# Hops and products of the pair matrix as straight programs, two 64-wide blocks to a PSUM bank

## The diff under test

The loops over column blocks become straight programs with constant addresses. Where the features are 64 wide, two column blocks (2 x 192 of 512 columns) share a PSUM bank, so that one signal, one wait and one series of VectorE instructions serve two blocks; a round is then 13 spans instead of 25 blocks. At width 128 a span stays one block. In the hops GpSimd's lots stay 5 scatters to a signal, with 13 signals a hop as before; in the products a lot is 5 (64 wide) or 3 (128 wide). VectorE's per-block helpers take a range of blocks. `HOP_LOTS = (20, 18)` names the numbers that stood there.

```diff
-    def product(self, before, out, rest, parts, after, batches, keep=(), unrolled=False):
+    def product(self, before, out, rest, parts, after, batches, keep=()):
+        each = 2 if w == D else 1
+        spans = [(b, min(each, NB - b)) for b in range(0, NB, each)]
...
-                    with l.loop((k + 1) * per - done) as i:
-                        for s in range(2):
-                            l.eng.wait_ge(free[s], i + done)
-                            l.eng.sem_inc(l.sink, 1)
-                            column(s, i * (2 * P) + (done * 2 + s) * P)
...
+                for n, (b0, c) in enumerate(spans):
...
+                    if n >= 2:
+                        e.wait_ge(free, n - 1)
+                        e.sem_inc(l.sink, 1)
+                    for k in range(c):
+                        first, last = (b0 + k) * P, min((b0 + k + 1) * P, PW)
+                        for b in range(NB):
...
+                            ins = e.matmul(ps[n % 2][0:last - first, k * 3 * w:(k + 1) * 3 * w], self.m[:, b, first:last],
                                            parts[:, b, :], start=b == 0, stop=b == NB - 1)
+                    ins.then_inc(full, 1)
...
+                for n, (b0, c) in enumerate(spans):
+                    rows = min(P, PW - b0 * P)
+                    l.eng.wait_ge(full, n + 1)
+                    l.eng.tensor_reduce(out[0:rows, b0:b0 + c, :], ps[n % 2][0:rows, 0:c * 3 * w].rearrange("p (b c f) -> p b f c", c=3, f=w),
+                                        AX.X, ALU.add).then_inc(l.sem, l.add(1))
                     l.eng.wait_ge(l.sem, l.done())
-                    l.eng.sem_inc(free[s], 1)
-                    after(l, b)
+                    l.eng.sem_inc(free, 1)
+                    after(l, b0, c)
...
-                place_batches(l, self.K, *batches, full[0], (BATCH * batches[1] + NB // 2) // (NB // 2 + 1))
+                place_batches(l, self.K, *batches, full, -(-BATCH * batches[1] // len(spans)))
...
     def hops(self, x, count, deg, finish):
+        spans = [(b, min(2, NB - b)) for b in range(0, NB, 2)]
+        first_lot, lots = HOP_LOTS
...
+                for hop in range(count):
+                    for n, (b0, c) in enumerate(spans):
+                        g = hop * len(spans) + n
+                        if g >= 2:
+                            e.wait_ge(free, g - 1)
+                            e.sem_inc(l.sink, 1)
+                        for k in range(c):
+                            first, last = (b0 + k) * P, min((b0 + k + 1) * P, PW)
+                            for b in range(NB):
+                                if n + k == 0 and b % (2 if hop else few) == 0:
+                                    e.wait_ge(ready, hop * NB + min(b + (2 if hop else few), NB))
                                     e.sem_inc(l.sink, 1)
+                                ins = e.matmul(ps[g % 2][0:last - first, k * 3 * D:(k + 1) * 3 * D], self.m[:, b, first:last],
+                                               parts[hop % 2][:, b, :], start=b == 0, stop=b == NB - 1)
+                        ins.then_inc(full, 1)
...
-                place_batches(l, self.K, 20, 18, full[0], 5, (held, held_in))
+                place_batches(l, self.K, first_lot, lots, full, 5, (held, held_in))
```

More of the change, by code:

```diff
@@ L41 @@
 HELD_BUILD = 17
+HOP_LOTS = (20, 18)
 BIG = 3.0e38
@@ L949, in product @@
             ps = [st.enter_context(nc.psum_tensor(fresh(f"aggps{s}"), [P, 512], F32)) for s in range(2)]
[L950 to L953, removed]
+            ready, full, free, kept = sem("x_ready"), sem("aggfull"), sem("aggfree"), sem("aggkept")
             def tensor(l):
[L956 to L961, removed]
-                            l.eng.sem_inc(l.sink, 1)
-                        ins = l.eng.matmul(ps[s][:, 0:3 * w], self.m[:, b, bass.ds(at, P)],
-                                           parts[:, b, :], start=b == 0, stop=b == NB - 1)
[L965 to L970, removed]
-                        for s in range(2):
-                            column(s, s * P, first=s == 0)
-                    done = k * per + (k == 0)
-                    with l.loop((k + 1) * per - done) as i:
-                        for s in range(2):
-                            l.eng.wait_ge(free[s], i + done)
-                            l.eng.sem_inc(l.sink, 1)
-                            column(s, i * (2 * P) + (done * 2 + s) * P)
[L979 to L984, removed]
@@ new lines, in tensor @@
+                e = l.eng
+                for n, (b0, c) in enumerate(spans):
+                    if self.stored:
+                        for k, (c0, c1) in enumerate(self.columns):
+                            if c0 == b0 * P:
+                                e.wait_ge(self.loaded[k], 16)
+                                e.sem_inc(l.sink, 1)
[5 more added lines that the diff above has]
+                        for b in range(NB):
+                            if n + k == 0 and b % few == 0:
+                                e.wait_ge(ready, b // few + 1)
+                                e.sem_inc(l.sink, 1)
+                            ins = e.matmul(ps[n % 2][0:last - first, k * 3 * w:(k + 1) * 3 * w], self.m[:, b, first:last],
+                                           parts[:, b, :], start=b == 0, stop=b == NB - 1)
+                    ins.then_inc(full, 1)
@@ L992, in vector @@
                 l.eng.memset(out[:, NB - 1, :], 0.0).then_inc(l.sem, l.add(1))
-                def drain(s, b, rows=P):
-                    l.eng.tensor_reduce(one_block(out, b)[0:rows, :], ps[s][0:rows, 0:3 * w].rearrange("p (c f) -> p f c", c=3),
-                                             AX.X, ALU.add).then_inc(l.sem, l.add(1))
-                    l.eng.wait_ge(l.sem, l.done())
-                    l.eng.sem_inc(free[s], 1)
-                    after(l, b)
[L1000 to L1010, removed]
+                for n, (b0, c) in enumerate(spans):
[3 more added lines that the diff above has]
+                                        AX.X, ALU.add).then_inc(l.sem, l.add(1))
+                    l.eng.wait_ge(l.sem, l.done())
+                    l.eng.sem_inc(free, 1)
+                    after(l, b0, c)
                 l.eng.wait_ge(l.sem, l.done())
@@ L1038, in hops @@
             z, rest = (sb(n, [P, few, D], F32) for n in ("hop_z", "hop_rest"))
[L1039 to L1043, removed]
+            ready, kept, full, free = (sem(n) for n in ("hop_ready", "pairs_kept", "hop_full", "hop_free"))
@@ L1045, in tensor @@
+            held, held_in = sb("held_beside_hops", [P, lots, 2, BATCH], I32), sem("held_in_hops")
             def tensor(l):
                 e = l.eng
[L1048 to L1051, removed]
-                            e.sem_inc(l.sink, 1)
-                        ins = e.matmul(ps[s][:, 0:3 * D], self.m[:, b, bass.ds(at, P)], parts[hop % 2][:, b, :], start=b == 0, stop=b == NB - 1)
-                    ins.then_inc(full[s], 1)
@@ L1096, in split, with drain @@
                     v.wait_ge(l.sem, l.done())
[L1098 to L1101, removed]
-                    v.wait_ge(l.sem, l.done())
[L1103 to L1110, removed]
+                def drain(hop, n, b0, c):
+                    g, rows = hop * len(spans) + n, min(P, PW - b0 * P)
+                    s = g % 2
+                    last = hop == count - 1
+                    blocks, at = slice(b0, b0 + c), slice(2 * s, 2 * s + c)
+                    out = x[0:rows, blocks, :] if last else z[0:rows, at, :]
+                    v.wait_ge(full, g + 1)
+                    v.tensor_reduce(out, ps[s][0:rows, 0:c * 3 * D].rearrange("p (b c f) -> p b f c", c=3, f=D), AX.X, ALU.add).then_inc(l.sem, l.add(1))
+                    v.wait_ge(l.sem, l.done())
+                    v.sem_inc(free, 1)
+                    v.tensor_tensor(out, out, (dinv if last else twice)[0:rows, blocks].unsqueeze(2).to_broadcast([rows, c, D]), ALU.mult).then_inc(l.sem, l.add(1))
+                    if last:
+                        finish(l, blocks)
+                    else:
+                        split((hop + 1) % 2, blocks, z[:, at, :], rest[:, at, :])
+                        v.sem_inc(ready, c)
                 inverse_root(l, dinv[:, :], deg, t[:, :])
@@ L1125, in vector @@
                 for hop in range(count):
[L1126 to L1136, removed]
-                    drain(hop, 0, NB - 1, tail)
+                    for n, (b0, c) in enumerate(spans):
+                        drain(hop, n, b0, c)
                 v.wait_ge(l.sem, l.done())
@@ L1142, in sync @@
                 cells = self.K.pairs[0:NP * PW, 0].rearrange("(b p j) -> p b j", p=P, j=PW)
-                l.eng.dma_start(held[:, :, :, :], self.K.queue[20:38, :, :, :].rearrange("n p two k -> p n two k")).then_inc(held_in, 16)
+                l.eng.dma_start(held[:, :, :, :], self.K.queue[first_lot:first_lot + lots, :, :, :].rearrange("n p two k -> p n two k")).then_inc(held_in, 16)
```

(29 more changed lines are left out.)

## What the kernel has to compute

```python
def layer0(x, row, col):                      # 4 hops
    for _ in range(4):
        w = dinv[row] * dinv[col]
        x = segment_sum(w[:, None] * x[row], col, n)
    return x

def conv(h, W, b):                            # layer 2, used three times
    hw = h @ W
    return segment_sum(hw[src] * norm, dst, n) + b
...
x = layernorm(x + layer0(x)); x = layernorm(x + layer1(x))
x = layernorm(x + layer2(x)); x = layernorm(x + layer3(x))
```

## The kernel as it stood

| | before |
|---|---|
| time, median of 3 runs | 5118.8 us (5112.93 to 5123.05) |
| span of the profiled execution (its own time is not listed apart from those three) | 5115.3 us |
| instructions in it | 73473 |
| PE / PEld busy | 2786.2 / 2263.0 us |
| DVE / ACT / POOL busy | 3740.5 / 1684.8 / 3479.2 us |
| hops, POOL's scatters in them (L474) | 242.4 us in 252 |

### One profiled run, no edit

How to read it: one execution, slowest core, us unless ns; L and a number is a source line. 1 busy time by engine, 2 the same in 40 slices (tenths; PEclk the granted TensorE clock), 3 DMA queues, 4 the chain that set the end, 5 groups by cost and what they waited for, 6 DMA issues and landing times. The chain is left out here.

```text
span 5115.3 us, 73473 instructions
## 1 busy us (share of the span) xinstructions
PE 2786.2 (54%) x17919; PEld 2263.0 (44%) x17920; DVE 3740.5 (73%) x6918; ACT 1684.8 (33%) x5068; POOL 3479.2 (68%) x3350
## 2 busy tenths in 40 slices
PE   5566298845555555377753455465534354555543
PEld 1344266534444445254632445354433344544443
DVE  6666344457777777445666899999996799999997
ACT  0266100001111111100001565655642446556563
POOL 4688666577777777355527777777754777777771
PEclk7777599867666666687876565555555555655555
DMA  4500295167777776600012222222212222222210
GB/s 48 146 1 1 89 212 119 36 186 219 214 216 215 219 225 201 206 9 4 2 33 55 53 47 53 48 52 53 48 18 62 48 53 48 52 53 48 53 35 16
DMA packets 481593, 446.76 MB, mean 87 GB/s; under 512 B 123995, under 2 KB 428446, under 8 KB 480941
## 3 DMA queue, kind: packets, MB, share of 16 engines
q1 hardware_dynamic: 226490, 202.24, 15.0%
q0 software_dynamic: 116768, 136.51, 11.9%
q10 hardware_dynamic: 138066, 104.78, 7.6%
HBM read 306.93 MB, written 136.34 MB: 87 GB/s over the span
## 5 line engine op out<-in xcount | busy, mean ns | idle before, releaser
L2448 POOL DMA_INDIRECT tg<-tab_d,tail_ids x1632 | 1701.5, 1043 | 532.0 <-issue 496.7
L2481 PE MATMUL acc<-msg,sum_hot 128*96 128x65 f32 x3264 | 547.0, 366 | 803.8 <-ACT msg L2555 656.5
L1630 POOL DMA_INDIRECT xg<-tab_d,src_i x784 | 768.7, 981 | 245.8 <-issue 238.1
L2481 PEld LDWEIGHTS acc<-msg,sum_hot 128*96 128x96 f32 x3264 | 529.4, 279 | 820.1 <-issue 820.1
L2473 PE MATMUL hr<-near_table,near_hot 128*128 x4896 | 635.2, 274 | 330.8 <-ACT pr L2528 237.8
L2473 PEld LDWEIGHTS hr<-near_table,near_hot 128*128 128x128 f16 x4896 | 501.8, 108 | 465.5 <-issue 358.3
L474 POOL DMA_INDIRECT sorted_edges_d<-place_batch x294 | 298.9, 1017 | 239.7 <-DMA place_batch<-place_queue_d 98.5
L2528 ACT ACTIVATE pr<-hr 128x396 f32<-128x396 f32 x576 | 272.3, 481 | 426.1 <-PE hr L2473 423.9
L2542 ACT ACTIVATE msg<-tg,coef_b 128x64 f32<-128x64 f32 x1632 | 398.5, 336 | 2.6 <-DVEq L2962 2.6
L1644 PE MATMUL hq<-ex,sameU 128*128 128x128 f32 x1568 | 275.4, 356 | 221.4 <-DVEq L1748 190.7
L2779 DVE TENSOR_REDUCE scal<-prod 128x17 f32<-128x1088 f32 x288 | 370.5, 1286 | 9.8
(11 more groups left out here) (509 smaller groups left out, 5851.4 us busy)
## 6 DMA issues: line engine op xcount, KB each, us to landing
spread_d<-zeros ACTq DMA_DIRECT2D x56, 896.0 KB
ex<-spread_d SPq DMA_DIRECT2D x112, 448.0 KB, 5.7
msg_d<-back ACTq DMA_DIRECT2D x112, 448.0 KB
near_hot<-head_row_d SPq DMA_DIRECT2D x96, 408.0 KB
tg<-tab_d,tail_ids POOLq DMA_INDIRECT x1632
idsU<-dst_short_d SPq DMA_DIRECT2D x112, 224.0 KB, 6.5
pairs_d<-pair_m SPq DMA_DIRECT2D x3, 4800.0 KB
pair_m<-pairs_d SPq DMA_DIRECT2D x3, 4800.0 KB, 19.9
```

Source lines behind the costliest of these rows:

```text
L1630: l.eng.indirect_dma_start(xg[j.c % ROWS][:, half * H + k, :], None, K.tab1, bass.IndirectOffsetOnAxis(ap=src_i[:, t:t + 1], axis=0)).then ...
L2448: e.indirect_dma_start(tg[:, u % TAILS * GQ + k, :], None, K.tab3, bass.IndirectOffsetOnAxis(ap=K.tail_ids[:, u * GQ + k:u * GQ + k + 1], ...
L2481: ins = e.matmul(sums[:, bass.ds(at[k], D + 1)], sum_hot[u % 2][:, k, :], msg[u % QN][:, k, :], start=False, stop=False, skip_group_check= ...
```

## Timing with the edit

New time over old: 0.9895, so faster.

The changed kernel takes 5064.4 us (median of 4 runs, 5059.8 to 5067.8) where the kernel before took 5118.6 (median of 4): a ratio of 0.9895, 95% interval 0.9882 to 0.9907, so 54 us or 1.05% less. The profiled run took 5063.0 us, with a span of 5061.0.

The account below looks back on a forecast made before the run. With TensorE faster, GpSimd's scatters were to bound the hops and narrow products. Savings of 47 us in the hops, 16 and 19 in the narrow products and 3 in the wide one sum to 85: 5034 us, 8 in 10 within 5012 to 5068.

Parts of the forecast that it names:

- the bound: Hops and narrow products: GpSimd's scatters bound them once TensorE is faster; 47, 16 and 19 us saved.
- of the loop and of addresses from registers: Hops' TensorE: 150 ns a matmul in the loop against 89 straight; 2500 matmuls would need about 235 us, not 325.
- the length of GpSimd's chain: Hops: 252 scatters every 1.265 us take 319 us, end near 945; next stage near 947 instead of 993.8.
- the 17 us given to the first lot and the first signal: Narrow products: fetching the first lot and awaiting the first signal add 17 us to 71 us of scatters.
- The 128-wide product: Wide product: 625 matmuls of 384 columns at 169 ns each, bound by columns; 3 us saved.
- The way to slower: Hops: instruction fetches over busy DMA queues starve TensorE; stage about 480 us, kernel 5175; slower 0.05.

## Looking back

### Why: the direction and the bound were right, the savings too large

The prediction was 5034 us, 85 saved; 54 were. The 5064.4 us lie inside its range of 5012 to 5068, near the upper end. Of the 85 us, 15 are missing in the hops (the four rounds of layer 0), 3 and 9 in the two 64-wide products and 3 in the 128-wide one; the rest of the kernel lost and gained about 5 us each.

**What made TensorE faster.** The prediction read 150 ns a matmul in the loop against 89 in straight code as the price "of the loop and of addresses from registers". It is the addresses, together with one register instruction a matmul that goes with them. With the loops kept and the addresses constant (the other blocks' products left out) the kernel took 5061.0 us, 0.987 of the kernel before beside it, where the change has 0.9895; its first product ran 580 matmuls in 50.8 us, and it executed 3850 instructions fewer than the kernel before, one for each matmul in the loops. Straight code with one block to a bank took 5066.8 us, a ratio of 0.9882, so sharing the bank takes nothing off the time. The changed kernel runs 601 matmuls of 192 columns in 49.86 us, 83 ns each. The Trainium skill, "TensorE: Matmul & The Clock Gate", section on the back-to-back issue gap, gives columns / 2.4 + 2.5 ns at full clock as the gap of isolated matmuls, 82.5 ns for 192 columns, and says that a stream with weight loads takes longer than that at few columns. The trace, with a weight load to each matmul and a granted clock of 1.00, has 83 ns, the isolated figure. The Trainium skill, "Runtime: NRT & Kernel Launch", section on instruction fetch mechanics, calls a taken branch costly where its target is not among the instructions already fetched, one reason to unroll; here 580 matmuls passed through the turns of a loop, 50 to a turn, without a pause in the first product; the one pause in that kernel's loops, of 7.4 us, stood in the first turn of the fourth hop.

**What took the gain back.** The main cause of the measured outcome is that GpSimd now sets the end of the hops. TensorE is busy 113 us less there, but the 252 scatters beside it, 1.265 us apart, end at 957 us, when TensorE has been done since 837, and the stage saves 32 us. With half of those scatters moved out the hops took 245.8 us instead of 355.1; with half of the 56 moved out the first product took 69.8 instead of 90.3. The prediction named this bound and gave 47, 16 and 19 us for the hops and the two narrow products; 31.9, 13.2 and 10.1 came. Two blocks to a signal may have cost some of it: with the old loops at constant addresses, where the first signal comes after one block, GpSimd waited 4.9 us for it instead of 9.4 and the hops took 350.6 us instead of 355.1. Straight code with one block and 3 scatters to a signal had 355.4, so this is not shown.

**The step that failed: the length of GpSimd's chain.** The sum let the scatters of the hops run without a pause from the first signal on, and started the next stage 2 us behind the last one. But the 114th scatter came after 10.7 us without a reason in the profile, and the stage began 4.0 us after the last scatter's end: with a wait for the first signal some 1 us longer, and a second pause of 1.7 us, that is the 15 us missing in the hops. What causes the long pause stays open. It could have been read beforehand: the trace of the kernel before has it at the same scatter, 10.9 us long, at a time when TensorE set the pace and the scatters had slack.

```profile
790.45 0.96 POOL L474 DMA_INDIRECT sorted_edges_d<-held_beside_hops  x1 [10.92 <-issue]
```

For the products no way out of the stage was counted; 5.7 us in the first and 10.4 us in the third passed from the last scatter to the next stage. Before the change VectorE ended these stages, and 1.4 and 1.8 us passed from its last instruction. Part of this miss was hidden by luck: the 17 us given to the first lot and the first signal came to some 13 in both. For the third product the prediction also took 108.2 us as the stage's length, from a window that began 3.1 us too early; the stage was 105.2.

**The 128-wide product.** 3 us were given to it, none came: 129.3 us both times. There 384 columns a matmul fill the time, as the prediction said, and the register's addresses were hidden: 580 matmuls took 95.7 us in the old loop and 605 took 100.3 straight, about 165 ns each.

**What was not foreseen.** The dense stage behind the first product lost 4.5 us: it ran at half the clock from the start (0.50), where the kernel before had full clock for the first 13 us (0.64 in all). The clock fell while TensorE stood idle for 23 us ahead of the stage, but that idle time is not needed for it: with half of the product's scatters moved out TensorE was idle for 2.45 us there, as in the kernel before (2.46), and the stage still fell to half the clock within 4 us and took 50.1 us. Why stays open.

**The way to slower.** Straight code starved by full DMA queues did not happen to the changed kernel: with the DMA engines at a share of 1.03 in the first 233 us of the hops, the 601 matmuls of a hop ran in one piece. In the straight kernel with one block to a bank TensorE did pause, up to 5.2 us, at multiples of about 125 matmuls, and with half of the hops' scatters moved out, the hops' TensorE program being that of the changed kernel, it paused three times in the second hop, 1.3 to 1.9 us each. One of the two instruction queues carried 140 packets, 2.29 MB, after the change and 127, 2.08 MB, before, 16.4 KB each. The Trainium skill, "Runtime: NRT & Kernel Launch", section on instruction fetch mechanics, has instructions fetched in blocks of 256; 125 matmuls and their weight loads are about one such block. In the traces a packet of that queue had landed 1.3 to 3.5 us before the end of each of these pauses of 0.9 us or more, and 3.0 us before the end of a pause of 7.4 us in the old loops at constant addresses. So late fetches fit; no run changed the fetching, and that they are the cause is not shown.

### What to carry to other kernels

When an engine gets faster, add up the next one's chain, with its pauses and its way out to the barrier, over the whole stage, before the saving is written down; a pause that cost nothing in the old trace becomes part of the new time. A matmul whose address comes from a loop register can be slower than its data allow (here 150 ns, against 83 to 88 with constant addresses); changing the address to a constant in a trial run shows what it costs before the loop is unrolled. When two blocks share one signal, ask who waits for the first signal.

### What the runs showed of the hardware

- TensorE, 192 columns: in the hops' loop with addresses from a register, 6.84 us for 50 matmuls and 0.66 us at a turn; in the same loop with constant addresses, 47.0 us for 547 in one piece (86 ns each); straight, 49.9 us for 601 (83 ns). At 384 columns the loop with register addresses was as fast as straight code, about 165 ns a matmul.
- GpSimd, in the hops and in the stage that held scatters alone: one every 1.265 us whether the DMA engines are full (share 1.03) or idle (0.02); the pause before the 114th scatter in the hops was there in all six kernels traced, 10.7 to 12.9 us long, and another of 1.7 to 4.1 us before the 226th where all 252 stood there. In the changed kernel a stage that GpSimd ended with a scatter passed to the next one 4.0, 5.7 and 10.4 us later.
- TensorE's granted clock was full (1.00) for the first 13 us of a dense stage in one kernel and then half (0.50); in another it fell within 4 us of the stage's start. Both came from a product at full clock, with 2.46 and 2.45 us of idle time between.
